# The last expert of each stage, with its tiles in the outer loop

## What was changed

The last expert of each stage (e == E - 1) goes through all eight slices of the middle layer for its first chunk of tiles, then through all eight for the next chunk. In the middle stage the chunks stay four, four and two tiles. In the gated stages the last expert has two chunks of two tiles instead of one of four: 16 steps of half the width. `at_step` gives slice and chunk of a step. A chunk's sums are read and scattered when its step with the last slice is done, and slices 4 to 7 are split in the expert's first four steps. All other experts keep their order. The diff holds this alone.

```diff
--- before.py
+++ after.py
@@ -907,6 +907,21 @@
 
         ACT0, DOWN0, RAW0, XT0, READ0, OUT0 = 2, F_T * C, RAW_RING, NMISC, C, 2
 
+        def chunks(e):
+
+            return [(0, NT // 2), (NT // 2, NT)] if gated and e == E - 1 else CH
+
+        def steps(e):
+            return F_T * len(chunks(e))
+
+        def at_step(e, st):
+
+            n = len(chunks(e))
+            return (st % F_T, st // F_T) if e == E - 1 else (st // n, st % n)
+
+        def ends_at(e, st):
+            return at_step(e, st)[0] == F_T - 1
+
         def experts(one):
 
 
@@ -994,10 +1009,11 @@
                 last.then_inc(turned, 1)
 
             def down(e, st):
-                f, (t0, t1) = st // C, CH[st % C]
+                f, c = at_step(e, st)
+                t0, t1 = chunks(e)[c]
                 pe.wait_ge(act_done, e * S + (st + 1 + ACT0))
                 if f == 0:
-                    pe.wait_ge(read_out, e * C + (st + 1))
+                    pe.wait_ge(read_out, e * C + min(c, C - 1) + 1)
                 for t in range(t0, t1):
                     at = slice((t - t0) * P, (t - t0 + 1) * P)
                     last = product(pe, ps_down[:, t, :], [a[:, st % A_RING, at] for a in (act_hi, act_lo)],
@@ -1007,10 +1023,11 @@
 
             def into(e, st, b):
 
-                f, (t0, t1) = st // C, CH[st % C]
-                if st < C:
+                f, c = at_step(e, st)
+                t0, t1 = chunks(e)[c]
+                if f == 0:
                     pe.wait_ge(xt_done, e * NI + (t1 // 2 + XT0))
-                if st % C == 0:
+                if c == 0:
                     pe.wait_ge(raw_lo, e * F_T + (f + 1 + RAW0))
                 pe.wait_ge(act_done, e * S + (st + 1))
                 for j in range(IN):
@@ -1031,7 +1048,7 @@
                 turn(0, i)
 
             def one(e, b, left):
-                for st in range(LAG, S):
+                for st in range(LAG, steps(e)):
                     into(e, st, b)
                     if st in ITEM_AT and left:
                         turn(e + 1, ITEM_AT[st])
@@ -1039,7 +1056,7 @@
                 for st in range(LAG):
                     if left:
                         into(e + 1, st, 1 - b)
-                    down(e, S - LAG + st)
+                    down(e, steps(e) - LAG + st)
 
             experts(one)
 
@@ -1064,8 +1082,8 @@
                                bias=bias[:, b, f:f + 1]).then_inc(silu_done, 1)
 
             def next_slice(e, st, left):
-                if st % C == 0:
-                    f = st // C
+                f, c = at_step(e, st)
+                if c == 0:
                     if f + AHEAD < F_T:
                         high_part(e, f + AHEAD)
                     elif left:
@@ -1073,8 +1091,9 @@
 
             def read_sums(e, st, b):
 
-                t0, t1 = CH[st % C]
-                if st == S - C:
+                c = at_step(e, st)[1]
+                t0, t1 = chunks(e)[c]
+                if c == 0:
                     act.wait_ge(landed, e + 1)
                 act.wait_ge(down_done, e * S + (st + 1 + DOWN0))
                 act.wait_ge(gates_set, e + 1)
@@ -1089,16 +1108,16 @@
                 next_slice(0, st, 1)
 
             def one(e, b, left):
-                for st in range(LAG, S):
+                for st in range(LAG, steps(e)):
                     hidden(e, st, b)
-                    if st - LAG >= S - C:
+                    if ends_at(e, st - LAG):
                         read_sums(e, st - LAG, b)
                     next_slice(e, st, left)
                 for st in range(LAG):
                     if left:
                         hidden(e + 1, st, 1 - b)
-                    if S - LAG + st >= S - C:
-                        read_sums(e, S - LAG + st, b)
+                    if ends_at(e, steps(e) - LAG + st):
+                        read_sums(e, steps(e) - LAG + st, b)
                     if left:
                         next_slice(e + 1, st, left - 1)
 
@@ -1159,10 +1179,10 @@
 
             def add_bias(e, st, b):
 
-                c = st % C
+                c = at_step(e, st)[1]
                 dve.wait_ge(gates_set, e + 1)
                 dve.wait_ge(read_out, e * C + (c + 1 + READ0))
-                for j in range(*CH[c]):
+                for j in range(*chunks(e)[c]):
                     dve.scalar_tensor_tensor(out[:, b, j, :], db[:, b], gcol[:, b, j:j + 1], out[:, b, j, :],
                                              ALU.mult, ALU.add).then_inc(out_done, 1)
 
@@ -1193,8 +1213,8 @@
                     if left:
                         activate(e + 1, st, 1 - b)
                         next_slice(e + 1, st, left - 1)
-                    if S - LAG + st >= S - C:
-                        add_bias(e, S - LAG + st, b)
+                    if ends_at(e, steps(e) - LAG + st):
+                        add_bias(e, steps(e) - LAG + st, b)
 
             experts(one)
```

## What the kernel has to compute

```python
def _L0_ffn_ref(x, gate_w, up_w, up_b, gw, gb, down_w, down_b, ...):
    h = x.reshape(-1, Dm)
    scores = jax.nn.sigmoid(h @ gate_w.T)
    cap = math.ceil(T / E * TOP_K)
    topk_score, topk_ids = jax.lax.top_k(scores.T, cap)
    xin = h[topk_ids]
    up = jnp.einsum('ecd,efd->ecf', xin, up_w) + up_b[:, None, :]
    g = jnp.einsum('ecd,efd->ecf', xin, gw) + gb[:, None, :]
    eo = jax.nn.silu(g) * up
    eo = jnp.einsum('ecf,edf->ecd', eo, down_w) + down_b[:, None, :]
    flat = (eo * topk_score[..., None]).reshape(-1, Dm)
    out = jnp.zeros_like(h).at[topk_ids.reshape(-1)].add(flat)
    ...
x = x + 0.5 * _L0_ffn_ref(_layernorm(x, axis=-1), ...)
x = x + _L0_attn_ref(_layernorm(x, axis=-1), ...)
x = x + 0.5 * _L0_ffn_ref(_layernorm(x, axis=-1), ...)
```

## Where the time went without the edit

| what | us |
| --- | --- |
| median of 3 runs | 2496.37 |
| lowest, highest | 2496.11, 2499.33 |
| the profiled execution's own time | 2502.61 |
| its span | 2500.8 |
| TensorE busy in the span | 2270.6 (91%) |
| VectorE busy | 1675.5 (67%) |
| first gated stage: last four scatters begin | 787.80 to 793.40 |
| attention's first instructions after it | 801.1 |
| middle stage: last ten scatters begin | 1674.85 to 1692.88 |
| last gated stage: last four scatters begin | 2487.55 to 2493.14 |

### Profiler output for the unedited kernel

The page is one execution under the profiler, slowest core; times in us unless marked ns, Lnnn a source line. Parts: engine busy times, 40 slices in busy tenths (PEclk is TensorE's granted clock), DMA queues, the critical chain, the costliest instruction groups (busy, mean ns, idle before and its releaser), DMA issues. The chain is left out here.

```text
span 2500.8 us, 37491 instructions
## 1 busy us (share of the span) xinstructions
PE 2270.6 (91%) x13372; PEld 1962.8 (78%) x13372; DVE 1675.5 (67%) x3538; ACT 889.7 (36%) x1607; POOL 876.7 (35%) x902
## 2 busy tenths in 40 slices
PE   6998999999995899964899999975898999999997
PEld 5787888888885677662799998874787888888886
DVE  5785777777773666655566666644675777777775
ACT  5221333333331666510233333325121333333332
POOL 4201233333322777511144444434211233333332
PEclk9997999999998899955899999997997999999998
DMA  5003354444543100031234344425012454444442
GB/s 171 26 26 109 111 141 120 133 125 115 140 125 79 59 20 18 22 119 28 69 79 80 83 80 83 82 26 177 22 35 87 118 131 129 110 138 129 131 128 43
DMA packets 153846, 228.16 MB, mean 91 GB/s; under 512 B 32961, under 2 KB 104385, under 8 KB 153537
## 3 DMA queue, kind: packets, MB, share of 16 engines
q1 hardware_dynamic: 102832, 157.82, 20.1%
q0 software_dynamic: 39936, 55.93, 13.2%
q10 hardware_dynamic: 10896, 12.07, 1.4%
HBM read 171.36 MB, written 54.39 MB: 90 GB/s over the span
## 5 line engine op out<-in xcount | busy, mean ns | idle before, releaser
L1063 ACT ACTIVATE me_act_f<-me_in,me_bias 128x512 f32<-128x512 f32 (+1 forms) x192 | 119.4, 622 | 297.1 <-PE me_in L125 275.7
L1063 ACT ACTIVATE f1e_silu<-f1e_in,f1e_bias 128x512 f32<-128x512 f32 x128 | 88.2, 689 | 339.2 <-PE f1e_in L125 288.7
L1063 ACT ACTIVATE f2e_silu<-f2e_in,f2e_bias 128x512 f32<-128x512 f32 x128 | 88.2, 689 | 339.1 <-PE f2e_in L125 288.5
L123 PE MATMUL f1e_in<-f1e_xt_hi,f1e_w_hi 128*128 128x512 f32 x512 | 203.0, 397 | 2.4 <-DVE f1e_xt_lo L1123 2.3
L123 PE MATMUL f2e_in<-f2e_xt_hi,f2e_w_hi 128*128 128x512 f32 x512 | 203.0, 397 | 2.4 <-DVE f2e_xt_lo L1123 2.3
L125 PE MATMUL f2e_in<-f2e_xt_hi,f2e_w_lo 128*128 128x512 f32 x512 | 202.3, 395 | 0.0
L125 PE MATMUL f1e_in<-f1e_xt_hi,f1e_w_lo 128*128 128x512 f32 x512 | 202.3, 395 | 0.0
L124 PE MATMUL f2e_in<-f2e_xt_lo,f2e_w_hi 128*128 128x512 f32 x512 | 201.8, 394 | 0.0
L124 PE MATMUL f1e_in<-f1e_xt_lo,f1e_w_hi 128*128 128x512 f32 x512 | 201.8, 394 | 0.0
L123 PE MATMUL me_down<-me_w_hi,me_act_hi 128*128 128x256 f32 x640 | 182.7, 286 | 0.0
L124 PE MATMUL me_down<-me_w_lo,me_act_hi 128*128 128x256 f32 x640 | 179.8, 281 | 0.0
(11 more groups left out here) (445 smaller groups left out, 6971.6 us busy)
## 6 DMA issues: line engine op xcount, KB each, us to landing
f_raw<-in_ffn_w SPq DMA_DIRECT2D x256, 384.0 KB
m_raw<-in_moe_w SPq DMA_DIRECT2D x64, 256.0 KB
f1s_x_all<-in_x SPq DMA_DIRECT2D x8, 512.0 KB, 9.0
after_ffn<-f1s_out SPq DMA_DIRECT2D x8, 512.0 KB, 3.0
after_moe<-ma_x_all SPq DMA_DIRECT2D x32, 128.0 KB, 1.7
m_h<-mr_h SPq DMA_DIRECT2D x16, 256.0 KB, 2.2
f2s_x_all<-after_moe SPq DMA_DIRECT2D x8, 512.0 KB, 8.4
out<-f2s_out SPq DMA_DIRECT2D x8, 512.0 KB, 3.0
```

Of the source, the lines that this page charges most:

```text
L123: pe.matmul(out, lh, rh, start=first, stop=False, skip_group_check=True)
L1063: act.activation(dst[:, st % 2, 0:n], ps_in[st % 2][0][:, 0:n], func, bias=bias[:, b, f:f + 1]).then_inc(silu_done, 1)
```

## A guess before measuring

TensorE was taken to run without gaps until each expert stage's tail, where scatters 1.86 us apart bound the kernel. Terms: 14.2 - 0.5 + 2 x 1.9 = 17.5 us, so 2496.4 - 17.5 = 2478.9 us, range 2475.0 to 2483.5.

## On the chip

Run time stayed within half a per cent, down by 0.47%.

| what | before | with the change |
| --- | --- | --- |
| median, us | 2496.37 | 2485.66 |
| lowest to highest of 5 runs, us | 2496.11 to 2499.33 | 2483.51 to 2488.15 |
| ratio, 95% interval | | 0.9953 [0.9938, 0.9968] |
| span of the profiled execution, us | 2500.8 | 2483.9 |

The change makes the kernel faster by 10.7 us by the medians, 8.0 to 15.5 us by the interval. The two traces differ by 16.9 us.

What follows compares the result with a forecast made beforehand.

Steps and rivals of the forecast that it cites:

- Middle stage, gain: Middle stage's tail: eight scatters run beside matmuls, two remain; the last starts at about 1678.7 instead of 1692.88, 14.2 us less.
- Middle stage, cost: Middle stage's last expert: four-tile steps keep 2.8 us of TensorE against 1.75 us on VectorE; 0.5 us put there.
- Gated stages: Each gated stage's last expert: tail 4.5 us shorter, waits and narrower matmuls cost 2.6 us, so 1.9 us net.
- The tail: Each gated stage's tail loses two scatters, 3.7 us, and two reads, 0.8 us: 4.5 us.
- laid out by hand: Gated last expert: step 4 waits 1.65 us for VectorE, the first down product 0.25 us for the read.
- The narrower matmuls: Gated stages' last experts: narrower matmuls cost about 0.3 us.
- The stage after: Stage behind the middle tail: the forecast's sum has no term for it.
- The rival: All three stages: late raw weights stall TensorE some 2.5 us each, 30 us against 20 saved, 2506 us; slower: 0.02.

Runs made afterwards that it cites:

- the first comparison: The whole change timed against the kernel before: median 2485.66 against 2496.37 us, ratio 0.9953 [0.9938, 0.9968].
- its second trace: The kernel before, run again with no edit: ratio 0.9999 [0.999, 1.0008], medians 2500.01 and 2500.57 us; trace span 2495.2 us.
- The first trace of before: Profile of the kernel before, unedited, from the original measurement: span 2500.8 us, its execution 2502.6 us, median of its runs 2496.37 us.
- the four traces with a short middle tail: Change, ratio 0.9953; change again, 0.9941; only the middle stage changed, 0.9950; kernel before with eight scatters left out, 0.9952.
- the four with a long one: Kernel before; before again, ratio 0.9999; only the gated stages changed, 0.9992; change with the middle stage's scatters held back, 1.0001.

## Review

### Why the prediction was off

The forecast was 2478.9 us, 17.5 us less, with 2475.0 to 2483.5 us as its range. The kernel took 2485.66 us in the first comparison, 10.7 us less. The direction and the mechanism were right: the kernel is faster because eight of the middle stage's last ten scatters now run beside TensorE. When those eight were held back until all sums were ready, with the rest of the change in place, the time was that of the kernel before (ratio 1.0001 [0.9991, 1.0011]), and the last expert's stretch, from its gates to its last scatter, went from 67.3 to 82.5 us.

The sizes were too good. Below, "the gates" is the moment at which VectorE sets the last expert's gates, and the expert's stretch is the time from there to the start of its last scatter.

- Middle stage, gain. Forecast: the last scatter starts 3.5 us after TensorE's end, at 1678.7 instead of 1692.88 us, 14.2 us less. Measured: 3.9 us after it, where the kernel before has 17.2 us in its second trace, so 13.3 us. The first trace of before holds one scatter of 2.83 us among its last ten, where the second has 1.64, and I took the last scatter's time from it, 1.2 us too late. TensorE's end I had at 1675.2 us, 0.8 us later than the trace's 1674.4, and by luck the two errors partly cancel.
- Middle stage, cost. Forecast: 0.5 us, all in the first steps. Measured: TensorE ends 63.4 us after the gates instead of 62.5, 0.9 us. The step that failed is that only the weight slices were priced. The expert wasn't free of gaps before, as the forecast had it: it had one wait of 1.4 us, which the change shortens to 0.8 us. A second wait, 1.4 us, comes where the four sums of the second chunk are read (1.57 us) and get their bias (1.68 us) ahead of a two-tile step of 1.4 us. Gain less cost is 12.4 us and not 13.7.
- Gated stages. Forecast: 1.9 us each. Measured: the expert's stretch went from 47.0 to 45.8 us, 1.2 us each. The tail gave the 4.5 us that were forecast (8.0 us from the last reads to the last scatter, now 3.6). The time from the gates to the last reads grew by 3.3 us, where 2.6 were forecast. The three waits of TensorE show 2.3 us of idle time, as laid out by hand: 1.4, 0.4 and 0.5 against 1.65, 0.25 and 0.4. But each costs about 0.15 us more from start to start, since matmuls that don't wait start 0.12 us apart and overlap in the records: 2.7 us. These 0.4 us are one mis-sized term. The narrower matmuls are the other: 0.3 us forecast, 0.55 us measured, as a slice takes 2 x 2.14 us instead of 4.21. VectorE's activation on 256 columns took 0.48 + 0.31 + 0.43 us against 0.42 + 0.3 + 0.43, of which only the last stood in the forecast's rows.
- The stage after. Forecast: nothing, without a reason given. Measured: the stretch from the last stage's first statistics to its first expert's gates is 1.6 us longer in the four traces with a short middle tail than in the four with a long one, and one of the four short ones is the kernel before with eight scatters left out. So this much is given back behind the tail. Of it 1.4 us arise in the first 60 us, where TensorE's granted clock is at 0.50 for about 2 us longer behind a short tail: between 50 and 57 us after the first statistics its mean is 0.61 to 0.69 behind short tails and 0.80 to 0.83 behind long ones. That the clock is the cause is argued, and why it follows the tail is open.

Together 12.4 + 2 x 1.2 - 1.6 = 13.2 us, a ratio of 0.9947. The comparisons gave 0.9953 [0.9938, 0.9968] and 0.9941 [0.9927, 0.9954]. So of the 6.8 us that the first medians fell short of the forecast, the four terms explain 4.3. The other 2.5 us lie within the scatter of a median of five executions: single ones of one program lie up to 9 us apart (2482.2 to 2491.6 us for the change when it was timed again). A range of 8.5 us around a sum with four terms and a scatter of this size was too narrow at its upper end.

The rival, raw weights that come too late for slices 4 to 7 so that the kernel takes 2506 us, didn't occur: each wait of TensorE in the changed experts is for VectorE or ScalarE, and neither of these waits for a transfer there.

The Trainium skill, "Perfetto Trace Analysis", section "DMA Instruction — SWDGE (GPSIMD)", says that such an instruction ends in the profile when its descriptors are written, not when the data has moved. The trace agrees: behind the last scatter of the middle stage's last but one expert GpSimd waits another 2.2 us for the transfer. That wait is the same before and after the change (2.25 and 2.22 us; 2.3 to 2.7 us in the six later traces), so it left the forecast's difference alone.

### What to carry to other kernels

In a chain of stages look at each tail without TensorE and count what is still sent there one by one; work that a loop order can finish earlier is worth nearly its full time, here 13.3 of the 14.9 us that eight scatters take at 1.86 us each. Price with it everything that now falls between narrower steps, the reads of finished sums as much as the weights: a wait appeared where 3.3 us of extra work, one engine behind the other, met steps of 1.4 us. For a gain of half a per cent take each duration from more than one trace, and from stretches between fixed events rather than from the span.

### What the hardware showed that I had not expected

- A scatter that usually takes 1.55 to 1.97 us in the records took 2.83 us once in eight traces, and with TensorE idle beside it, the whole tail moved by 1.2 us.
- Matmuls with 256 columns instead of 512 cost more than half: at full granted clock a slice went from 4.21 to 4.28 us with 12 more matmuls, (4.28 - 4.21) / 12 = 6 ns for each. The Trainium skill, "TensorE: Matmul & The Clock Gate", section "Step-by-step: what each phase is for", gives a fixed 2.5 ns per matmul beside its columns. By that figure the eight slices would cost 0.24 us, an estimate; the trace has 0.55 us, and the trace decides.
- A stage took 1.6 us more where the tail ahead of it had become 12 to 14 us shorter. Behind a short tail TensorE's granted clock was at 0.50 for some 20 to 22 us of the stage's first 57 us, behind a long one for some 18.
